# Two scaled units in place of three at the end of a fused decoder layer, in a new order of work

**Profile.** One profiled execution on the slowest core, in us unless ns is written; L12 is line 12 of the kernel. 1 busy time (PEld: TensorE's weight loads), 2 busy tenths in 40 slices (PEclk: granted clock), 3 DMA queues, 4 the chain that ended last, 5 costly groups with the idle time before them and its releaser, 6 DMA issues.

```text
span 62.2 us, 1334 instructions; the slowest of 8 cores (60.8 to 62.2 us)
## 1 busy us (share of the span) xinstructions
PE 56.1 (90%) x437; PEld 42.6 (69%) x437; DVE 48.5 (78%) x136; ACT 42.8 (69%) x100; POOL 34.8 (56%) x67
## 2 busy tenths in 40 slices
PE   2999979999999999999999999999999999978700
PEld 0335747688886599899748988597587988755400
DVE  1054048979999779999999999999969898996830
ACT  2610084987796876899987999866965978986300
POOL 4006007000808910199988995188298969899800
PEclk9999999999999999999999999999999999999996
DMA  0793754959400000000000000000000000002672
GB/s 0 197 162 76 214 194 136 244 150 271 170 0 0 11 0 0 0 0 11 11 0 0 5 0 0 0 0 0 0 0 0 11 0 0 0 0 79 248 258 90
DMA packets 2614, 3.94 MB, mean 63 GB/s; under 512 B 432, under 2 KB 1072, under 8 KB 2608
## 3 DMA queue, kind: packets, MB, share of 16 engines
q1 hardware_dynamic: 2464, 3.87, 24.1%
q10 hardware_dynamic: 144, 0.00, 0.1%
HBM read 2.82 MB, written 1.05 MB: 62 GB/s over the span
## 4 chain that ended last, share of the span: by engine, by line
PE 38%; DVE 19%; ACT 12%; POOL 11%; DMA 10%; issue 3%; SPq 1%; POOLq 0%; DVEq 0%
PE bank L1001 25%; DMA wq_sb<-in_wq 10%; ACT xn L570 3%; POOL yout L401 3%; PE bank L1151 3%; POOL rstd L391 3%; POOL sums L415 3%; DVE pT_lo L836 3%; DVE oscale L844 2%; PE bank L1059 2%; ACT prob L556 2%; ACT pT_hi L563 2%; ACT L580 2%; PE bank L1178 2%; PE bank L1165 2%
## 5 line engine op out<-in xcount | busy, mean ns | idle before, releaser
L691 DVE BATCH_NORM_STATS2 st<-x 128x6 f32<-128x512 f32 x10 | 6.9, 695 | 5.1 <-DMA x<-in_x 5.0
L363 POOL TENSOR_TENSOR rstd<-var,mhalf 128x2 f32<-128x2 f32 x4 | 2.8, 699 | 14.1 <-DVE var L703 14.1
L1010 PE MATMUL bank<-warm 128*128 128x512 bf16 x14 | 5.8, 577 | 1.2 <-DVE warm L695 1.2
L391 POOL TENSOR_TENSOR rstd<-var,mhalf 128x2 f32<-128x2 f32 (+1 forms) x10 | 6.5, 645 | 0.8
L415 POOL TENSOR_TENSOR sums<-x 128x256 f32<-128x256 f32 (+1 forms) x10 | 5.9, 619 | 0.4 <-DVE x L864 0.3
L1001 PE MATMUL bank<-v_hi,pT_hi 128*128 128x256 f16 x20 | 5.5, 273 | 0.0
L1001 PE MATMUL bank<-v_lo,pT_hi 128*128 128x256 f16 x20 | 5.5, 272 | 0.0
L1001 PE MATMUL bank<-v_hi,pT_lo 128*128 128x256 f16 x20 | 5.5, 272 | 0.0
L408 POOL TENSOR_TENSOR xv<-x,late_sb 128x512 f32<-128x512 f32 x4 | 5.1, 1276 | 0.0
L570 ACT ACTIVATE xn<-x,shift,rstd 128x256 f32<-128x256 f32 x8 | 4.5, 596 | 0.8 <-DVE shift L722 0.8
L556 ACT ACTIVATE prob<-bank,ebias,exp_scale 128x128 f32<-128x128 f32 (+3 forms) x8 | 4.9, 616 | 0.0
(11 more groups left out here) (148 smaller groups left out, 170.9 us busy)
## 6 DMA issues: line engine op xcount, KB each, us to landing
x<-in_x SPq DMA_DIRECT2D x4, 256.0 KB, 3.9
out_y<-yout SPq DMA_DIRECT2D x3, 256.0 KB, 2.4
wk_sb<-in_wk SPq DMA_DIRECT2D x1, 256.0 KB, 3.2
wq_sb<-in_wq SPq DMA_DIRECT2D x2, 128.0 KB, 6.3
wvT_sb<-in_wvT SPq DMA_DIRECT2D x1, 256.0 KB, 5.9
wfT_sb<-in_wffnT SPq DMA_DIRECT2D x1, 256.0 KB, 4.6
ctx_sb<-in_ctx_kv SPq DMA_DIRECT2D x2, 128.0 KB, 4.8
late_sb<-in_late SPq DMA_DIRECT2D x1, 256.0 KB, 4.9
```

The source lines that it names most:

```text
L363: nc.gpsimd.tensor_tensor(rstd0[b][:, tiles], var0[b][:, tiles], mhalf[:, tiles], ALU.pow)\
L391: nc.gpsimd.tensor_tensor(rstd[k][u][:], var[k][u][:], mhalf[:, 0:n], ALU.pow).then_inc(rstd_ready[k], 1)
L691: return nc.vector.bn_stats(dst.rearrange("p i s -> p (i s)"), src[:, first:first + 2, :].rearrange("p i c -> p c i"))
L1010: mm(WF_BANK[:], warm[:, 0:P], warm[:], start=True, stop=True)
```

**Old kernel.**

| | before |
|---|---|
| median of 3 runs | 63.5 us (63.44 to 64.92) |
| profiled execution, its own time | 63.88 us |
| span of its slowest core (of 60.8 to 62.2) | 62.2 us |
| TensorE busy | 56.1 us (90%), 437 matmuls |
| VectorE busy | 48.5 us (78%), 136 instructions |
| ScalarE busy | 42.8 us (69%), 100 instructions |
| GpSimd busy | 34.8 us (56%), 67 instructions |
| granted clock of TensorE, per core | 0.985 to 1.000 |

**Computes.**

```python
# x: (16, 512, 256), ctx: (16, 64, 256), all f32
x = x + attention(layernorm(x), Wq, bq, Wk, bk, Wv, bv)         # causal, one head of 256
u = layernorm(x)
h = u @ ctx.T                                                    # per sequence
x = x + (gelu(h) * h) @ ctx
xh = layernorm(x) @ H                                            # Hadamard matrix, 256 x 256
s  = max(max(abs(xh), axis=-1), 1e-5) / 7                        # per row
xq = clip(round(xh / s), -8, 7) * s
t  = ternary(weight)                                             # -1, 0 or 1
ws = max(mean(abs(weight), axis=1), 1e-5)                        # per output column
return x + xq @ (t * ws).T
```

**Modification.**

`SCALED` loses unit 2. Its last product then uses `tern` alone, and VectorE does what the two ways of before did in two steps: a product with both scales, written back to the bank, and an addition of the residual from there. The column scales of the weights no longer enter unit 2's row scale. Besides, the lists of all engines are put in a new order, from the loads to the output.

```diff
-SCALED = (2, 3, 4)
+SCALED = (3, 4)
...
             def output_last(u):
...
+                if u not in SCALED:
+                    parts = [place_a(u)[:, j * C:(j + 1) * C] for j in range(UNITS[u][2])]
+                    link(*[nc.vector.scalar_tensor_tensor(part, part, qs[u][:, j:j + 1], wsb[:], ALU.mult, ALU.mult)
+                           for j, part in enumerate(parts)])
+                    for part, i in zip(parts, tiles_of(u)):
+                        nc.vector.tensor_tensor(yout[b][:, i, :], part, x3[b][:, i, :], ALU.add).then_inc(y_ready[u], 1)
+                    return
```

The loads (`load_x(1, 1)` is now issued ahead of `load_ctx()`), and GpSimd's list from the middle on:

```diff
+            ternary_weights()
             input_with_bias(0, 0)
             input_with_bias(0, 1)
+            input_with_bias(1, 0)
             value_lo(0)
-            input_with_bias(1, 0)
-            ternary_weights()
-            ternary_level(0)
             unit_rstd(1, 0)
-            weight_rest()
             value_lo(1)
             input_with_bias(1, 1)
-            ternary_level(1)
+            ternary_level(0)
+            weight_rest()
             unit_rstd(1, 1)
             unit_rstd(1, 2)
+            ternary_level(1)
             halves(0)
             unit_rstd(1, 3)
+            unit_rstd(2, 0)
             unit_rstd(1, 4)
             halves(1)
-            unit_rstd(2, 0)
+            unit_rstd(2, 1)
             halves(2)
+            halves(3)
             output_step(0)
-            unit_rstd(2, 1)
             output_step(1)
-            halves(3)
+            unit_rstd(2, 2)
             halves(4)
-            unit_rstd(2, 2)
             unit_rstd(2, 3)
+            output_step(2)
+            unit_rstd(2, 4)
+            output_step(3)
             output_added(0)
             output_added(1)
-            output_step(2)
-            output_step(3)
-            unit_rstd(2, 4)
             output_step(4)
```

The ends of VectorE's and of TensorE's list:

```diff
             gated(2)
-            shift(4)
             quant_scale(0)
+            gated(3)
             cross_attended(2)
-            crossed_stats(1)
             crossed_stats(2)
-            gated(3)
+            cross_attended(3)
             gated(4)
+            crossed_stats(3)
             quant_scale(1)
-            cross_attended(3)
             cross_attended(4)
-            crossed_stats(3)
+            output_rows(0)
             quant_scale(2)
-            output_rows(0)
+            crossed_stats(4)
             quant_scale(3)
             output_rows(1)
             quant_scale(4)
-            crossed_stats(4)
             output_last(2)
...
+            gated_context(3)
+            quant_transposes(0)
             hadamard(1)
             sums_transposes(2)
-            gated_context(3)
             gated_context(4)
-            quant_transposes(0)
+            ternary(0)
             hadamard(2)
             sums_transposes(3)
             quant_transposes(1)
-            ternary(0)
+            hadamard(3)
             sums_transposes(4)
-            hadamard(3)
             ternary(1)
             quant_transposes(2)
             hadamard(4)
+            ternary(2)
             quant_transposes(3)
-            ternary(2)
             quant_transposes(4)
```

More of the change, by code:

```diff
@@ L320, in _ @@
             load_wf()
+            load_x(1, 1)
             load_ctx()
-            load_x(1, 1)
             load_cT()
@@ L614, in _ @@
             value_hi(0, 0)
+            normalise_input(1, 1)
             normalise_input(1, 0)
             value_hi(0, 1)
-            normalise_input(1, 1)
             input_hi(1, 0)
+            normalise_input(1, 3)
             exp_bias(0, 0)
+            exps(0, 0)
             normalise_input(1, 2)
-            normalise_input(1, 3)
-            exps(0, 0)
+            exps(0, 1)
             input_hi(1, 1)
@@ L625, in _ @@
             prob_hi(0, 0)
-            exps(0, 1)
+            prob_hi(0, 1)
+            exps(0, 2)
             value_full(1, 0)
-            prob_hi(0, 1)
-            value_hi(1, 0)
-            exps(0, 2)
             query_hi(1, 0)
@@ L633, in _ @@
             exps(0, 3)
+            prob_hi(0, 2)
+            value_hi(1, 0)
+            value_hi(1, 1)
+            value_full(1, 1)
             weight_levels()
-            prob_hi(0, 2)
+            exp_bias(1, 0)
             prob_hi(0, 3)
-            value_full(1, 1)
-            value_hi(1, 1)
-            exp_bias(1, 0)
             exps(1, 0)
@@ L656, in _ @@
             normalised_taken(2)
+            normalise(3)
             sums_taken(0)
-            normalise(3)
             gelu(2)
+            normalised_taken(3)
             normalise(4)
-            normalised_taken(3)
+            gelu(3)
             normalised_taken(4)
+            rounding(0)
             sums_taken(1)
-            gelu(3)
             gelu(4)
-            rounding(0)
+            quantised_taken(0)
             sums_taken(2)
             rounding(1)
-            quantised_taken(0)
             sums_taken(3)
@@ L673, in _ @@
             sums_taken(4)
+            quantised_taken(2)
             rounding(3)
-            quantised_taken(2)
             rounding(4)
@@ L918, in _ @@
             value_lo(0, 0)
+            value_scale()
             maximum(0, 0)
@@ L921, in _ @@
             value_lo(0, 1)
+            ternary_scale()
             maximum(0, 1)
             input_shift(1, slice(2, 4), 4)
-            ternary_scale()
             input_lo(1, 0)
+            weight_scale()
             maximum(0, 2)
+            ternary_step(0)
             maximum(0, 3)
+            ternary_step(1)
+            prob_lo(0, 0)
             input_lo(1, 1)
[L929 to L933, removed]
             prob_lo(0, 1)
             output_scale(0, 0)
+            attended(0, 0)
             query_lo(1, 0)
             query_lo(1, 1)
-            attended(0, 0)
             attended(0, 1)
             attended_stats(0)
+            output_scale(0, 1)
             maximum(1, 0)
-            output_scale(0, 1)
             maximum(1, 1)
             prob_lo(0, 2)
+            shift(0)
             prob_lo(0, 3)
             maximum(1, 2)
-            shift(0)
             maximum(1, 3)
+            attended(0, 2)
+            prob_lo(1, 0)
+            prob_lo(1, 1)
             output_scale(1, 0)
-            prob_lo(1, 0)
-            attended(0, 2)
-            prob_lo(1, 1)
             attended(0, 3)
             attended_stats(1)
-            output_scale(1, 1)
[L956 to L961, removed]
+            attended(1, 0)
+            prob_lo(1, 2)
+            attended(1, 1)
+            shift(1)
+            attended_stats(2)
+            gated(0)
+            output_scale(1, 1)
             prob_lo(1, 3)
+            shift(2)
             cross_attended(0)
-            shift(2)
             attended(1, 2)
@@ L967, in _ @@
             crossed_stats(0)
+            attended(1, 3)
             gated(1)
-            attended(1, 3)
             shift(3)
@@ L972, in _ @@
             cross_attended(1)
+            shift(4)
+            crossed_stats(1)
             gated(2)
-            shift(4)
             quant_scale(0)
+            gated(3)
             cross_attended(2)
-            crossed_stats(1)
             crossed_stats(2)
-            gated(3)
+            cross_attended(3)
             gated(4)
+            crossed_stats(3)
             quant_scale(1)
-            cross_attended(3)
             cross_attended(4)
-            crossed_stats(3)
+            output_rows(0)
             quant_scale(2)
-            output_rows(0)
+            crossed_stats(4)
             quant_scale(3)
@@ L1248, in _ @@
             ternary_sums()
+            scores(0, 1)
             input_transposes(1, 0)
-            scores(0, 1)
             input_transposes(1, 1)
             scores(0, 2)
+            query(1, 0)
             scores(0, 3)
+            query_by_low_weights(1, 0)
+            prob_transposes(0, 0)
             input_transposes(1, 2)
             input_transposes(1, 3)
-            query(1, 0)
-            prob_transposes(0, 0)
             value(1, 0)
             query(1, 1)
-            query_by_low_weights(1, 0)
             prob_transposes(0, 1)
+            query_of_low_input(1, 0)
             query_by_low_weights(1, 1)
-            query_of_low_input(1, 0)
+            query_of_low_input(1, 1)
             attend(0, 0)
-            query_of_low_input(1, 1)
+            value(1, 1)
+            prob_transposes(0, 2)
             attend(0, 1)
-            prob_transposes(0, 2)
-            value(1, 1)
-            prob_transposes(0, 3)
             scores(1, 0)
             scores(1, 1)
+            prob_transposes(0, 3)
             scores(1, 2)
@@ L1280, in _ @@
             attend(1, 0)
+            attend(1, 1)
+            context_scores(0)
             prob_transposes(1, 3)
-            context_scores(0)
-            attend(1, 1)
             attend(1, 2)
@@ L1292, in _ @@
             context_scores(2)
+            normalised_transposes(3)
             hadamard(0)
```

(10 more changed lines are left out.)

**Effect.** Run time went up by 1.0%.

| | before | after |
|---|---|---|
| median of 20 runs each | 63.36 us | 64.05 us |
| ratio, with its 95% interval | | 1.010 (1.0075 to 1.0124) |
| profiled execution, its own time | 63.88 us | 63.91 us |
| span of its slowest core (range over cores) | 62.2 (60.8 to 62.2) us | 62.2 (61.3 to 62.2) us |
| TensorE busy, matmuls | 56.1 us, 437 | 54.4 us, 433 |

The change made the kernel 1.0% slower, about 0.64 us, where 0.3 us less was forecast. The median lies at 64.05 us, just outside the range of 62.5 to 64.0. The ratio leaves out disturbed runs, in which some cores were slower than the others, and so gives 0.64 us where the medians of all runs are 0.69 us apart.

What follows compares the result with a forecast made beforehand. TensorE was taken to bound the kernel, allowing about 1.2 us, but VectorE less: 0.15 us later against 0.4 us given back, net 0.25 to 0.3 us less. Forecast 63.2 us against 63.5 before, range 62.5 to 64.0.

Steps and rivals of the forecast that it cites:

- The last store stays as it is: End of the kernel, after VectorE's last tile: the last store was taken as unchanged, adding nothing to the sum.
- The new order gives back 0.4 us in VectorE's other waits: VectorE: other short waits and work moved ahead, with unit 0's output before the third quantisation, give back 0.4 us.
- VectorE pays 0.15 us net: VectorE: two additions of about 0.41 us and a 0.1 us wait, 0.92 us, less the removed 0.77 us wait for GpSimd.
- TensorE would allow 1.2 us: TensorE, last 8 us: four products removed, 0.44 us, and 0.73 us of idle time closed between 52 and 58 us.
- A full TensorE up to 54 us can't gain from a new order, and the middle may lose: TensorE up to about 54 us: the same products remain, so a new order only keeps it full or opens a gap.
- The way to a slower kernel that was named: TensorE starved once in the middle and VectorE's two additions paid in full at the end: about 64.3 us.

**Why the prediction was wrong.**

The cause of the loss is the order of GpSimd's last calls, by way of the stores. The change puts the additions for the outputs of units 0 and 1 behind the scales of the later units, so the store of unit 1 is issued 1.2 us before VectorE's last tile and no longer 2.1 us before it. The stores of the last four units, 768 KB, then keep the 16 DMA engines full for 2.0 us at the end, where the last three, 512 KB, kept them full for 1.5 us before, and the span ends 3.06 us after the last tile in place of 2.56. With the two additions moved ahead again, and everything else of the change left in, that falls to 2.54 us and the kernel takes 63.30 us against 63.44 before (ratio 0.9988, 0.995 to 1.0025). That one move removes the slowdown of 1.0%, as far as the interval can tell; the last tile still ends 0.14 us later, or 0.2%.

- **"The last store stays as it is."** This step failed, and it decided the direction. The prediction carried its sum only to the end of VectorE's last tile, which it put 0.25 us earlier. Behind it lay a term that it took as fixed, and it grew by 0.50 us of the 0.64 us lost; with that alone, 0.25 us less would have been 0.25 us more. The very move that it welcomed, the scales of unit 2, and with them that of unit 3, ahead of GpSimd's 2.49 us of additions, is what delayed the stores. With the store of unit 1 cut from 256 to 32 KB the end fell from 3.06 to 2.79 us, which shows that the bytes ahead of the last store count; of the 0.23 us left there against the kernel before, 0.15 us goes with the last store, which is issued that much late behind the others.
- **The new order gives back 0.4 us in VectorE's other waits.** It gave back nothing. With the new order and all three units scaled, thus with no additions on VectorE, the last tile still ended 48.19 us after the first query product, against 48.05 before and 48.18 with the whole change. TensorE sets that end: its last product ends 47.66 us after the first query product, 0.50 us later than before, and VectorE's last tile starts 0.04 us after it. Before, that tile started 0.4 us after the last product. Most of the delay went into that slack, and 0.14 us came through. The delay is there when the last unit's Hadamard product starts (43.84 us against 43.35 by the same count). Most of it arises in one place: where both kernels had done the same products, TensorE was 0.1 us behind at 39.6 us and 0.5 us behind at 42.0 us, and in between it waited 0.34 us for ScalarE's copy ahead of the Hadamard product of unit 3. On TensorE's new list the last product of unit 0 and the transposes of unit 4 no longer stand between the transposes of unit 3, which that copy reads, and this product. That this move opened the wait is an argument; no run tried it alone.
- **VectorE pays 0.15 us net.** The last tile came 0.14 us later, but the agreement is a coincidence. The wait of 0.77 us for GpSimd did go. The additions took 0.76 us, close to the two of 0.41 us each that were forecast, and the wait for VectorE's own products 0.03 us and not 0.1. Yet they were off the critical path, as the run without them shows. In the old order they were on it: with two scaled units alone the last tile came 0.50 us later.
- **TensorE would allow 1.2 us.** The four matmuls (0.44 us) did go. The gaps that were to close opened further, from 0.73 to 1.52 us in the stretch of 52 to 58 us on the slowest core.
- **A full TensorE up to 54 us can't gain from a new order, and the middle may lose.** This held. TensorE was busy for 5.96 of the 6 us from 46 to 52 us, and then stood still for 0.34 us ahead of 53.04 us on the slowest core. The way to a slower kernel that was named, TensorE starved once in the middle and the two additions paid in full, came true in its first half alone. The additions cost nothing, and the stores, which that way left out, cost the 0.50 us.

The Trainium skill says in "DMA: Bandwidth & Descriptors", section "Issuing engines are not separate DMA queues", that transfers started by the scalar, sync or gpsimd engine run on the same 16 DMA engines and interleave, and that starting them from several engines saves only the sequencer's issue time. The runs agree: with the store of unit 2 issued by ScalarE the end took 3.11 us, no less than the 3.06 us of the changed kernel.

**What to carry to other kernels.**

Carry the sum to the last byte landed, not to the last tile computed: ask for each store when it is issued, how many bytes stand ahead of the last one, and whether the DMA engines have air in that stretch. Work that only feeds an early store looks free, as no engine waits for it; put behind work for later tiles, it pushes its bytes into the drain at the end. And where an addition is put beside a removed wait, look which engine sets the end afterwards, since a delay of the right size may have another cause.

**What the runs showed of the hardware.**

- Data start to move about 0.8 us after a store's issue: the store of unit 1 was issued at 58.01 us on the slowest core of the changed kernel, the DMA engines were 0.03 busy from 58.40 to 58.80 us and 0.85 busy from 58.80 to 59.20 us. A store of 256 KB with nothing close ahead of it landed 2.0 to 2.4 us after its issue in the kernel before (units 0 and 1, eight cores); the median over the three large ones was 2.6 us on the slowest core after.
- In a row the stores of one core moved at 385 GB/s in the first microsecond and at 330 GB/s in the second, on the slowest core of the changed kernel.
- SyncE's issue of a store took 0.33 to 0.35 us where nothing stood close ahead of it, and 0.41 to 0.45 us for those right behind another one. With one store issued by ScalarE, the last one took SyncE 0.50 to 0.53 us, though SyncE had issued nothing for 0.2 us.
- The eight cores start the first query product at times up to 1.5 us apart (10.10 to 11.59 us before), but from there on agree within 0.06 us to VectorE's last tile. Differences of 0.1 us can be read by that count, and can't by the span.
